# Matmuls without a reader in TensorE's waits between stages

### What does this kernel compute?

```python
h = _L0_tok_ref(x, ...)                       # three state-space layers, 750 -> 375 -> 187 steps
h = h + _L0_attn_ref(_layernorm(h), ...)      # 4 heads, output projection
h = h + _L0_ffn_ref(_layernorm(h), ...)       # 8 experts, top 2, gelu
h = h + _L1_attn_ref(_layernorm(h), ...)      # 1 head
h = h + _L1_ffn_ref(_layernorm(h), ...)       # 8 experts, top 2, relu
h = h + _L2_attn_ref(_layernorm(h), ...)      # 4 heads, relative positions, output projection
h = h + _L2_ffn_ref(_layernorm(h), ...)       # 8 private experts of double width, one shared
h = h + _L3_attn_ref(_layernorm(h), ...)      # 1 head
h = h + _L3_ffn_ref(_layernorm(h), ...)       # 16 experts, top 2, closing layer norm inside
```

### What does the change do?

A helper issues matmuls whose results nobody reads. Six come at the end of the state-space block, four in every norm but the closing one (after the first logarithm), two in the set-up block of the attentions without positions (L0, L1, L3), three at the end of the attentions with an output projection (L0, L2), and five at the end of every experts' stage. They write accumulator banks that are no longer needed at that point. Each is float32, 128 x 128 weights against 374 columns.

```diff
+def keep_busy(pe, times, bank, weights, columns):
+    for _ in range(times):
+        pe.matmul(bank, weights, columns, start=True, stop=True)
...
@@ ssm, tensor @@
                         add_pair(u, 0)
                         add_pair(u, 1)
+                pe.wait_ge(scanned, total)
+                keep_busy(pe, 6, work[:, 0:PART - 1], weights[:, IDENT:IDENT + 128], weights[:, 0:PART - 1])
...
@@ norm, tensor @@
                         pe.matmul(var[:, c, 0:CHUNK], self.w("mean"), squares[c][:, :], start=True, stop=True).then_inc(var_ready, 1)
+                    if not closing:
+                        pe.wait_ge(log_ready, 1)
+                        keep_busy(pe, 4, var[:, 0, 0:CHUNK], self.w("centre"), src[:, cols(0)])
...
@@ attention, set-up block @@
+                if not pos:
+                    @block.tensor
+                    def _(pe):
+                        keep_busy(pe, 2, S[0][:, 0, 0:CHUNK], self.w("centre"), xn[:, 0:CHUNK])
...
@@ attention, tensor, after the matmul into M of a late batch @@
+                            if at.i is None and b == 7:
+                                pe.wait_ge(exped, SLACK + n_items)
+                                keep_busy(pe, 3, S[0][:, 0, 0:CHUNK], self.w("centre"), xn[:, 0:CHUNK])
...
@@ ffn, tensor, after the loop over units @@
+                    keep_busy(pe, 5, hid[0][:, 0, 0:CHUNK], self.w("centre"), xn[:, 0:CHUNK])
```

### What does the profiler show before the change?

One profiled execution on the slowest core, in us unless ns is written; L12 is line 12 of the kernel. 1 busy time (PEld: TensorE's weight loads), 2 busy tenths in 40 slices (PEclk: granted clock), 3 DMA queues, 4 the chain that ended last, 5 costly groups with the idle time before them and its releaser, 6 DMA issues. The chain is left out here.

```text
span 2875.0 us, 37424 instructions
## 1 busy us (share of the span) xinstructions
PE 2406.3 (84%) x12107; PEld 856.6 (30%) x12107; DVE 2371.7 (82%) x2433; ACT 1498.5 (52%) x2784; POOL 1936.9 (67%) x1471
## 2 busy tenths in 40 slices
PE   6888888888888888888888888876988887889798
PEld 2222222222222222222222222212643435532432
DVE  6999999999999999999999999996535555622546
ACT  4454454444444444555555456543755644655565
POOL 5999999999999999899999999996200001100000
PEclk8999999999999999999999999898988998989999
DMA  4222222222222222233322222322000025200000
GB/s 155 76 89 77 87 84 83 84 78 84 89 82 80 89 78 86 70 92 109 87 81 86 73 68 79 102 70 94 1 1 1 1 58 135 59 0 1 1 1 11
DMA packets 100165, 192.68 MB, mean 67 GB/s; under 512 B 16528, under 2 KB 49552, under 8 KB 99344
## 3 DMA queue, kind: packets, MB, share of 16 engines
q1 hardware_dynamic: 99984, 190.46, 22.0%
HBM read 159.13 MB, written 15.14 MB: 61 GB/s over the span
## 5 line engine op out<-in xcount | busy, mean ns | idle before, releaser
L629 POOL TENSOR_TENSOR ssm_weighed<-ssm_state,ssm_c_rep 128x750 f32<-128x750 f32 (+2 forms) x960 | 1358.7, 1432 | 82.3 <-DVE ssm_state L576 78.7
L524 ACT ACTIVATE work<-work,a_neg 128x750 f32<-128x750 f32 (+3 forms) x960 | 784.4, 818 | 684.1 <-PE work L330 677.5
L330 PE MATMUL work<-ssm_stack,ssm_weights 96*128 96x512 bf16 (+3 forms) x2867 | 716.4, 333 | 323.8 <-DVE ssm_state L576 307.7
L576 DVE TENSOR_TENSOR_SCAN ssm_state<-work,ssm_dbx 128x750 f32<-128x750 f32 (+2 forms) x576 | 902.0, 1591 | 11.9 <-ACT work L524 6.3
L380 PE MATMUL ysum<-ssm_weighed,ssm_weights 128*64 128x375 f32 (+1 forms) x3584 | 797.2, 523 | 0.0
L576 DVE TENSOR_TENSOR_SCAN ssm_state<-work,ssm_pool_dbx 128x750 f32<-128x750 f32 (+2 forms) x384 | 614.8, 1601 | 6.0 <-ACT work L526 5.1
L619 POOL TENSOR_TENSOR ssm_pool_dbx<-ssm_rows_in,ssm_b_rep 128x750 f32<-128x750 f32 (+2 forms) x384 | 546.8, 1424 | 28.6 <-DMA ssm_rows_in<-dx_rows 28.5
L559 DVE TENSOR_TENSOR ssm_dbx<-work,ssm_b_rep 128x750 f32<-128x750 f32 (+2 forms) x576 | 494.6, 859 | 17.4 <-PE work L330 17.2
L330 PEld LDWEIGHTS work<-ssm_stack,ssm_weights 96*128 96x128 bf16 x2867 | 182.6, 98 | 1081.8 <-DVE ssm_state L576 689.1
L380 PEld LDWEIGHTS ysum<-ssm_weighed,ssm_weights 128*64 128x64 f32 x3584 | 180.5, 136 | 283.8 <-issue 255.4
L477 ACT ACTIVATE ssm_part<-ysum 128x375 bf16<-128x375 f32 (+1 forms) x136 | 65.7, 483 | 123.9 <-PE ysum L324 123.9
(11 more groups left out here) (447 smaller groups left out, 2486.3 us busy)
## 6 DMA issues: line engine op xcount, KB each, us to landing
ssm_rows_in<-dx_rows SPq DMA_DIRECT2D x614, 187.5 KB, 3.3
ssm_stack<-ssm_part SPq DMA_DIRECT2D x144, 93.8 KB, 2.9
ssm_rows_in<-dx_rows SPq DMA_DIRECT2D x52, 187.0 KB, 3.3
ssm_rows_in<-dx_rows SPq DMA_DIRECT2D x102, 93.5 KB, 2.7
skewL<-atL2pad SPq DMA_DIRECT2D x16, 282.0 KB, 3.6
dx_rows<-ssm_delta_x SPq DMA_DIRECT2D x12, 375.0 KB, 2.7
atL2sh<-skewL SPq DMA_DIRECT2D x16, 280.5 KB, 3.1
skewL<-atL2pad SPq DMA_DIRECT2D x16, 267.3 KB
```

The lines of the kernel that those rows point to most:

```text
L330: mm = pe.matmul(work[:, start + a:start + b], selector[:, 128 * (k % 16):128 * (k % 16) + 128], stack[gr.i % 2][k // 16][:, 2 * h + t, a: ...
L524: op = act.activation(later, later, ACT.Exp, scale=a_neg[:, PAIRS * gr.layer + k:PAIRS * gr.layer + k + 1])
L576: dve.tensor_tensor_scan(state[u % RING][:, 0:gr.width], work[:, at:at + gr.width], source[:, 0:gr.width], 0.0, ALU.mult, ALU.add).then_in ...
L629: pool.tensor_tensor(weighed[u % PAST][:, 0:gr.width], state[u % RING][:, 0:gr.width], repeated(c_rep, gr, h), ALU.mult).then_inc(weighed_ ...
```

### How long did it take before?

| | |
|---|---|
| time, median of 3 runs | 2880.93 us (2880.89 to 2881.16) |
| profiled execution, its own time | 2876.78 us |
| span of the profiled execution | 2875.0 us |
| TensorE busy | 2406.3 us (84%), 12107 matmuls |
| VectorE busy | 2371.7 us (82%) |
| ScalarE busy | 1498.5 us (52%) |
| GpSimd busy | 1936.9 us (67%) |
| mean granted TensorE clock | 0.957 |

### What happened to the run time?

New time over old: 0.9935, so faster.

The changed kernel took 2864.78 us (median of 8 runs, 2854.36 to 2871.95), the kernel before 2881.05 us (2876.14 to 2887.99): 16.3 us or 0.56% less. The ratio of the two, estimated over all runs, is 0.9935, interval 0.9921 to 0.9949. The profiled execution took 2865.67 us with a span of 2863.9 us; its mean granted clock is 0.966, TensorE is busy for 2432.7 us with 12247 matmuls, 140 more records than before: the change issues 70 dummies, and each float32 matmul leaves two records, so four matmuls stand as x8.

The account below looks back on a forecast made before the run. TensorE was taken to set the pace in the expert stages, its clock falling in waits at the seams. Gains and losses summed to 16.5 us, less 4 us for gaps still losing the clock: 2868.5 us, range 2857 to 2877.

Parts of the forecast that it names:

- Centring behind the experts: Norms after the experts of L0 and, in part, L1 and L3: about 2 us won each, 4 us in all.
- Routing: Small matmuls opening four expert stages: at most 2.6 us won in each, 6 us allowed since they may lower the clock.
- Attention ends: Ends of attention L0 and L2: 3 us won, the clock having fallen before the three dummies begin.
- Attention starts: Score and projection work opening attention L0, L1 and L3: 4.5 us won by a higher clock.
- The six dummies behind the state-space layers: First norm there starts some 2.7 us later and gets back about 1.7 of 4.42 us of centring: minus 1 us.
- the discount: Across all filled gaps: 4 us taken off the 16.5 us sum for gaps where the clock falls despite the dummies.
- The way to a slower end: At the stage seams, the clock falls anyway and dummies only delay the meeting points: 2888 us; chance of slower 0.05.

### Why was the prediction right, and where its sizes were off?

The forecast was 2868.5 us, 12.4 us or so under the kernel before; measured were 2864.78 us, 16.3 us under it. In the traces the part that the change works on, from the copy that closes the state-space layers to the last instruction, went from 885.75 to 864.95 us, 20.8 us less, and to 868.93 us in a second trace of the changed kernel, 16.8 us less.

**The cause was the one forecast.** The gain is TensorE's granted clock at the start of the stages. With all dummies (the added matmuls that nobody reads) in place, but cut from 374 to 8 columns, the kernel took 2881.09 us against 2881.96 us before (ratio 0.9992), and the four centring matmuls that open the norm behind L0's experts took 5.32 us at a granted clock of 0.50, as before the change. With full dummies the clock stays at 1.00 there and they take 2.75 us. In the first trace, centring (34.09 to 23.35 us over nine norms) and routing (the small matmuls that open an expert stage, 20.41 to 12.47 us over four stages) make 18.7 of the 20.8 us. The Trainium skill, "TensorE: Matmul & The Clock Gate", section "What's actually happening", says that the lower rate is TensorE's default and that activity releases it; the traces agree, with 0.50 after the gaps before and 1.00 after the filled ones.

**Centring behind the experts: 4 us forecast, 5.9 measured.** L0's, L1's and L3's norms won 2.5, 1.7 and 1.7 us; the one behind L2 ran at full clock before the change and won nothing. That five dummies "just fit" the gap held but for 0.4 us behind L0, L1 and L3: they take 3.41 us, and the first norm matmul behind L0's experts came 0.70 us after VectorE's last sum (2204.25 - 2203.55) where it had been 0.32 (2196.47 - 2196.15). Behind L2 they did not fit, and the norm came 1.2 us later (1.51 us after the last sum instead of 0.33). The sum of the forecast had no term for these hold-ups, 2.3 us in all; less them, the gain is 3.6 us.

**Routing: 6 us forecast, 7.94 measured.** The worry was that matmuls of so few columns let the clock fall themselves. In L0 the clock did fall during routing, and it took 4.21 us instead of 5.21; but there the gap in front was 2.33 us, against 1.01 us at the other three, so the trace doesn't tell the gap from the matmuls. The other three went to 2.75 us.

**Attention ends: 3 us forecast, 3.2 measured**, in the two centrings behind them (1.5 and 1.7 us). The clock had indeed fallen before these dummies began; they brought it back before the norm. At the end of L2 they also held the last sum up: its matmul started 1.36 us behind the product that it reads (2522.71 - 2521.35), where it had been 0.05 us, and the stage ended 1.0 us later for it.

**Attention starts: 4.5 us forecast, at most 3.9 measured** from the first projection to the next norm (1.6 us in L0, which also holds its dummies at the end, 1.1 in L1, 1.2 in L3). The clock is full for the first projections and falls a few us later, to 0.50 from 2221 us on in L1. This gain isn't shown to come from the dummies at the starts: with only the dummies at stage ends left in, L1 and L3 gained 1.6 and 1.7 us there, though their first projections ran at the lower clock.

**The six dummies behind the state-space layers: minus 1 us forecast, minus 1.5 in the first trace.** The first norm started 3.12 us later and its centring gave back 1.66. In the second trace of the changed kernel it gave back nothing, and without the six the kernel took 2855.75 us beside 2861.13 us for the full change on the same chip.

**The step that was mis-sized is the discount.** The terms had been summed to 16.5 us, and 4 us were taken off "for gaps where the clock falls in spite of the dummies". In the first trace it fell in no gap in front of a norm, and the stretch won 20.8 us; in the second it fell in two, of which only the one behind the state-space layers has dummies, and the stretch won 16.8 us. So such gaps exist, but no trace shows 4 us lost on top of the sum; the undiscounted 16.5 us was nearer to the 16.3 us of the medians. That it lies so near is in part luck: routing and centring won more than forecast, the hold-ups at the ends of the experts and of attention L2 had no place in the sum, and neither had the expert stages' own matmuls, which took 1.5 us less in spite of 2.3 us of hold-up.

**The way to a slower end did not come.** It was a kernel of 2888 us, in which the clock falls anyway and the dummies only hold up the points where all engines meet. The hold-ups are there (3.1 us behind the state-space layers, 0.4 to 1.2 us behind the experts, 1.0 us at the end of attention L2), but the clock stayed up in front of most work, which outweighed them.

### What carries over to other kernels?

Where TensorE's clock falls in the waits between stages, read the price from the first matmuls behind each wait, at both levels, and fill a wait only up to where another engine ends it anyway: the six dummies that ended 3.1 us after the last copy put the next stage back by 3.1 us. A wait in which the clock doesn't fall is better left alone: behind the experts of L2 the first matmuls ran at full clock before the change, and the dummies won nothing and cost 1.2 us. Dummies of 374 columns paid, the same dummies of 8 columns did not. They sat directly in front of the work that ran fast: those in the norms helped routing and not the centring, those at stage ends the centring and not routing. When the differences are smaller than what an unchanged part of the kernel scatters by, compare from a common event on, and in more than one trace.

### What was not expected of the hardware?

- Whether the clock falls in a given gap differs between executions of one kernel. Behind the six dummies at the end of the state-space layers, with the same gap of 2.74 to 2.75 us, centring took 2.75 us in one execution and 4.45 us in another; behind attention L1, where the change puts no dummies, 2.59 us from first centring to first variance matmul in one and 4.29 us in the other. The Trainium skill, "TensorE: Matmul & The Clock Gate", section "What's actually happening", says that the window in which the chip watches TensorE is free-running and does not reset when a kernel starts. That would make this a matter of where a gap happens to fall; the spread agrees, but no run here moved a gap on purpose.
- TensorE can be "busy" without rest and stay at the lower level. In the kernel with 8-column dummies, routing fills the window from 2134 us on: TensorE busy 3.00 of 3 us, granted clock 0.50, and it was still at 0.50 in the next one, where the first expert matmuls begin. What held it there, no run shows.

```profile
2134.00:2137.00 3.00, 3.00 (x15) 3.00 (x15) 0.00 (x0) 1.16 (x1) 2.52 (x6) 0.50 0.00 0
2137.00:2140.00 3.00, 3.00 (x13) 2.58 (x14) 0.71 (x2) 0.00 (x0) 0.00 (x0) 0.50 0.00 0
```

- The state-space part, with the same instructions in every kernel up to its closing copy, reached that copy between 1981.66 and 1998.68 us over eight profiled executions. That 17 us is as large as the whole gain, and it goes into the 10 to 28 us by which the times of one kernel spread where it was run eight times or more.
